# Stacked attention: other PSUM banks for scores and turned scores, and sums turned in 32-blocks by VectorE

## The edit

The scores of both halves get banks of their own (0 and 1, 2 and 3), so a half's scores wait for the maxima of the same half one batch earlier. The turned scores of both halves share banks 4 and 5, so they wait for the exponential of the half before. The parts of the maxima are turned, copied and placed one batch ahead instead of two (`turn_peaks(b + 1)` after `turned(b, 0)`, `take_peaks(b + 1)` between the two exponentials). In the three attentions without mask and bias (`grouped`), ScalarE's copy of the sums and TensorE's two transposes of them are gone: VectorE transposes the sums in blocks of 32 by 32 out of PSUM, inverts, multiplies in two instructions, and transposes the results, again in blocks, so that they come out with channels on the partitions. The transposes and copies ahead of the output projection are gone for these three. Columns of some weights are reordered on the host to match.

```diff
-        def attention_out(wo, bias=None, gem=None):
-
-
-            output["next"] = {"wo": wo, "bias": bias, "gem": gem}
+        def attention_out(wo, bias=None, gem=None, turned=True):
+
+            output["next"] = {"wo": wo, "bias": bias, "gem": gem, "turned": turned}

         def out_tensor(pe):
             if output["here"] is None:
                 return
+            gem, turned = output["here"]["gem"] is not None, output["here"]["turned"]
+            if not turned:
+                for h in range(2):
+                    for i in range(HB):
+                        last = pe.transpose(by_batch(h)[:, i], normed[:, HB * h + i], ident)
+                    last.then_inc(pe_done, P.step(f"ctxT{h}"))
             for h in range(2):
+                if gem:
+                    pe.wait_ge(vec_done, V.after(f"unshifted{h}"))
+                elif not turned:
+                    pe.wait_ge(act_done, A.after(f"ctx{h}"))
+                results = normed if turned and not gem else resultsT
                 for i in range(HB):
-                    last = pe.transpose(by_batch(h)[:, i], normed[:, HB * h + i], ident)
-                last.then_inc(pe_done, P.step(f"ctxT{h}"))
-            for h in range(2):
...
+            grouped = mask is None and bias is None
+            done_grouped = B * stages_so_far["grouped"]
+            done_turned = done - done_grouped
+            stages_so_far["grouped"] += grouped
...
+            def sums_bank(b):
+                return 6 + b % 2 if grouped else 6
+
+            def peaks_bank(b):
+                return 7 - b % 2 if grouped else 7
...
-                        if b or h:
-                            pe.wait_ge(half_max, 2 * (done + b) + h)
+                        if b:
+                            pe.wait_ge(half_max, 2 * (done + b) + h - 1)
+                        elif h == 1:
+                            for v in made:
+                                pe.wait_ge(vec_done, V.after(v))
                         for t in range(2):
...
-                                last = pe.matmul(by_batch(t)[:, i], tile_of(query_stack, t, HB * h + i, b),
+                                last = pe.matmul(by_batch(2 * h + t)[:, i], tile_of(query_stack, t, HB * h + i, b),
                                                  tile_of(key_stack, t, HB * h + i, b), start=alone,
...
                     def turn_peaks(b):

                         pe.wait_ge(peaks_split, done + b + 1)
-                        if b == 1:
-                            pe.wait_ge(peaks_copied, done + 1)
-                        pe.matmul(psum[0:PARTS * H, 6, 2 * T:3 * T], peak_parts[:], ident16[:], start=True,
+                        if b:
+                            pe.wait_ge(peaks_copied, done + b)
...
+                        pe.matmul(psum[0:PARTS * H, peaks_bank(b), 2 * T:3 * T], peak_parts[:], ident16[:], start=True,
                                   stop=True).then_inc(peaks_turned, 1)
...
                     def turned(b, h):

                         if h == 0:
                             pe.wait_ge(peaks_placed[b % 2], 32 * ((done + b) // 2 + 1))
-                        if b:
+                        if b or h:
                             if bias is None:
-                                pe.wait_ge(half_probs, 2 * (done + b) + h - 1)
+                                pe.wait_ge(half_probs, 2 * (done + b) + h)
                             else:
-                                pe.wait_ge(turned_biased, 2 * (done_biased + b) + h - 1)
-                        elif h == 0:
+                                pe.wait_ge(turned_biased, 2 * (done_biased + b) + h)
+                        else:
                             pe.wait_ge(vec_done, V.after("clear"))
                         for i in range(HB):
                             for t in range(2):
-                                last = pe.matmul(by_batch(2 + 2 * h + t)[:, i],
+                                last = pe.matmul(by_batch(4 + t)[:, i],
                                                  tile_of(key_stack, t, HB * h + i, b, stack_rows + PARTS),
                                                  tile_of(query_stack, t, HB * h + i, b, stack_rows + PARTS),
                                                  start=True, stop=True)
...
                     def weigh(b, h):

-                        if h == 0 and b:
+                        if h == 0 and grouped:
+                            if b >= 2:
+                                pe.wait_ge(sums_taken, done + b - 1)
+                            pe.wait_ge(peaks_copied, done + min(b + 2, B))
+                        elif h == 0 and b:
                             pe.wait_ge(sums_taken, done + b)
-                        if b == 0 or h == 1:
...
-                                last = pe.matmul(psum[LAT * i:LAT * i + 2 * (HD + 1), 6, h * T:(h + 1) * T],
-                                                 values[:, b, HB * h + i, (HD + 1) * t:(HD + 1) * (t + 2)],
+                                last = pe.matmul(psum[LAT * i:LAT * i + 2 * (HD + 1), sums_bank(b), h * T:(h + 1) * T],
+                                                 values[:, b, 2 * i + h if grouped else HB * h + i, (HD + 1) * t:(HD + 1) * (t + 2)],
                                                  probsT[:, HH * h + HB * t + i], start=t == 0, stop=t == 1)
                         last.then_inc(half_summed, 1)
...
                     def turn_sums(b):

                         pe.wait_ge(sums_taken, done + b + 1)
+                        pe.wait_ge(peaks_copied, done + min(b + 3, B))
                         if b:
                             pe.wait_ge(results_made, done + b)
...
                     for b in range(2):
                         scores(b, 0)
                         scores(b, 1)
-                        turn_peaks(b)
+                    turn_peaks(0)
                     for b in range(B):
-                        more = b + 2 < B
                         turned(b, 0)
-                        if more:
+                        if b + 1 < B:
+                            turn_peaks(b + 1)
+                        if b + 2 < B:
                             scores(b + 2, 0)
                         if b:
                             weigh(b - 1, 1)
-                        if more:
+                        turned(b, 1)
+                        if b + 2 < B:
                             scores(b + 2, 1)
-                        turned(b, 1)
-                        if b:
+                        if b and not grouped:
                             turn_sums(b - 1)
                         weigh(b, 0)
-                        if more:
-                            turn_peaks(b + 2)
                     weigh(B - 1, 1)
-                    turn_sums(B - 1)
+                    if not grouped:
+                        turn_sums(B - 1)

...
-                        act.copy(peaksT[0:PARTS * H, b % 2], psum[0:PARTS * H, 6, 2 * T:3 * T]).then_inc(peaks_copied, 1)
+                        act.copy(peaksT[0:PARTS * H, b % 2], psum[0:PARTS * H, peaks_bank(b), 2 * T:3 * T]).then_inc(
+                            peaks_copied, 1)
...
                         act.activation(flat(probsT[:, heads]),
-                                       banks(2 + 2 * h, 2) if bias is None else flat(biased_scores[:, heads]),
+                                       banks(4, 2) if bias is None else flat(biased_scores[:, heads]),
                                        ACT.Exp, scale=scale if bias is None else 1.0).then_inc(half_probs, 1)
...
                     act.preload_act_table(ACT.Exp)
                     take_peaks(0)
-                    take_peaks(1)
                     for b in range(B):
                         exponential(b, 0)
-                        if b:
+                        if b + 1 < B:
+                            take_peaks(b + 1)
+                        if b and not grouped:
                             take_sums(b - 1)
                         exponential(b, 1)
-                        if b + 2 < B:
-                            take_peaks(b + 2)
...
-                    take_sums(B - 1)
+                    if not grouped:
+                        take_sums(B - 1)
...
-                        vec.tensor_reduce(out, psum[:, 0:2, :].rearrange("p t (i k) -> p t i k", k=T), AXIS_X,
+                        vec.tensor_reduce(out, psum[:, 2 * h:2 * h + 2, :].rearrange("p t (i k) -> p t i k", k=T), AXIS_X,
                                           ALU.max).then_inc(half_max, 1)
...

+                    def normalise_grouped(b):
+
+                        sums = flat(small_sums).rearrange("p (h k c) -> p h k c", h=2, c=LAT)
+                        recs = row_rec[:].rearrange("p (h k t) -> p h k t", h=2, t=2)
+                        scaled = scaled_sums.rearrange("p (k h t d) -> p h k t d", h=2, t=2, d=HD)
+                        vec.wait_ge(half_summed, 2 * (done + b) + 2)
```

(101 more changed lines are left out.)

6 lines of the change are left out of this document (3 added, 3 removed).

## The program it belongs to

```python
def _L0_xattn_ref(query, key, value, ...):
    ...
    scores = jnp.einsum('bthd,bshd->bhts', wq, wk) / jnp.sqrt(jnp.float32(DH))
    probs = jax.nn.softmax(scores, axis=-1)
    attn = jnp.einsum('bhts,bshd->bthd', probs, wv)
    attn = attn.reshape(b, t, d)
    return attn @ wo_w.T + wo_b
# L2: values are exp(p*log(v) - z_max); the result is exp((z_max + log(attn)) / p) - shift, then @ Wout.T
# L3 attention: scores outside a sparse causal mask are -inf; L3 cross-attention: scores + slope[h] * -|q - k|
```

## Baseline

| what | value |
|---|---|
| time, median of 3 runs (lowest to highest) | 927.9 us (926.19 to 930.4) |
| profiled execution: time; span | 929.87 us; 927.7 us |
| busy: TensorE matmul (PE), VectorE (DVE), ScalarE (ACT) | 581.5, 536.2, 357.0 us |
| mean granted TensorE clock; in the stretch 340 to 375 us (L1 cross-attention) | 0.673; 0.55 |
| row maxima, L745, DVE: mean of one, count, idle before them | 1,224 ns, 80, 96.8 us (after PE, L509) |
| exponentials, L639, ACT (from PSUM): mean of one, count | 1,024 ns, 64 |
| weighing, L553, PE: idle before it | 5.2 us |

### Its profile

How to read it: one execution, slowest core, us unless ns; L and a number is a source line. 1 busy time by engine, 2 the same in 40 slices (tenths; PEclk the granted TensorE clock), 3 DMA queues, 4 the chain that set the end, 5 groups by cost and what they waited for, 6 DMA issues and landing times. The chain is left out here.

```text
span 927.7 us, 13387 instructions
## 1 busy us (share of the span) xinstructions
PE 581.5 (63%) x5182; PEld 318.8 (34%) x5182; DVE 536.2 (58%) x1126; ACT 357.0 (38%) x625; POOL 142.1 (15%) x101
## 2 busy tenths in 40 slices
PE   5989773784641449445555449599962786279723
PEld 2354451452311325222333235343340344034412
DVE  4777736655587556584000456467762686567467
ACT  2167642555472324353222325433321233223423
POOL 2874201000101100100000000016610000400030
PEclk9799975566685755755555655689985568655575
DMA  9200013000000210000000310000003000400000
GB/s 379 121 1 1 1 38 104 4 4 0 0 1 0 90 53 4 2 0 1 1 2 1 101 42 5 1 1 0 0 23 118 3 3 8 134 2 3 3 0 23
DMA packets 20157, 29.65 MB, mean 32 GB/s; under 512 B 3774, under 2 KB 15614, under 8 KB 19454
## 3 DMA queue, kind: packets, MB, share of 16 engines
q1 hardware_dynamic: 13614, 20.93, 6.4%
q10 hardware_dynamic: 6480, 7.87, 2.6%
HBM read 11.56 MB, written 0.52 MB: 13 GB/s over the span
## 5 line engine op out<-in xcount | busy, mean ns | idle before, releaser
L745 DVE TENSOR_REDUCE row_max<-psum 128x8 f32<-128x1024 f32 x80 | 97.9, 1224 | 96.8 <-PE psum L509 96.8
L639 ACT ACTIVATE probsT<-psum 128x1024 f32<-128x1024 f32 x64 | 65.5, 1024 | 42.8 <-PE psum L535 42.2
L509 PE MATMUL psum<-scratch 48*128 48x128 bf16 x640 | 48.5, 303 | 42.8 <-DMA scratch<-scratch 21.7
L553 PE MATMUL psum<-probsT,values 128*18 128x128 f32 x1024 | 62.1, 386 | 5.2 <-DVE probsT L780 3.3
L1971 PE MATMUL psum<-normedT_padded,weights_L 128*128 128x512 f32 x128 | 61.3, 623 | 0.0
L1802 PE MATMUL psum<-scratch,weights_L 128*32 128x8 f32 x1016 | 37.8, 212 | 37.0 <-ACT scratch L1828 37.0
L710 POOL TENSOR_TENSOR scratch<-scratch 128x1024 bf16<-128x1024 f32 x5 | 10.6, 2120 | 314.3 <-ACT scratch L621 314.3
L509 PEld LDWEIGHTS psum<-scratch 48*128 48x128 bf16 x640 | 29.5, 131 | 80.9 <-issue 49.8
L1773 DVE TENSOR_TENSOR residual<-residual,psum 128x1024 f32<-128x1024 f32 x1 | 1.2, 1222 | 82.8 <-PE psum L1815 82.8
L535 PE MATMUL psum<-scratch 51*128 51x128 bf16 x640 | 47.3, 296 | 0.0
L1828 ACT ACTIVATE scratch<-psum 128x8 f32<-128x8 f32 x128 | 22.7, 177 | 59.1 <-PE psum L1802 56.2
(11 more groups left out here) (328 smaller groups left out, 1234.5 us busy)
## 6 DMA issues: line engine op xcount, KB each, us to landing
scratch<-scratch SPq DMA_DIRECT2D x30, 128.0 KB
scratch<-scratch ACTq DMA_DIRECT2D x30, 128.0 KB
scratch<-scratch SPq DMA_DIRECT2D x60, 64.0 KB
scratch<-scratch ACTq DMA_DIRECT2D x60, 64.0 KB
weights_L<-in_L SPq DMA_DIRECT2D x1, 3160.0 KB, 19.1
weights_L<-in_L SPq DMA_DIRECT2D x1, 2561.0 KB, 24.7
weights_L<-in_L SPq DMA_DIRECT2D x1, 1958.0 KB, 13.2
weights_L<-in_L SPq DMA_DIRECT2D x1, 1476.0 KB, 6.8
```

Of the source, the lines that this page charges most:

```text
L509: last = pe.matmul(by_batch(t)[:, i], tile_of(query_stack, t, HB * h + i, b), tile_of(key_stack, t, HB * h + i, b), start=alone, stop=alon ...
L553: last = pe.matmul(psum[LAT * i:LAT * i + 2 * (HD + 1), 6, h * T:(h + 1) * T], values[:, b, HB * h + i, (HD + 1) * t:(HD + 1) * (t + 2)], ...
L639: act.activation(flat(probsT[:, heads]), banks(2 + 2 * h, 2) if bias is None else flat(biased_scores[:, heads]), ACT.Exp, scale=scale if b ...
L745: vec.tensor_reduce(out, psum[:, 0:2, :].rearrange("p t (i k) -> p t i k", k=T), AXIS_X, ALU.max).then_inc(half_max, 1)
```

## Timing with the edit

New time over old: 0.9714, so faster.

The kernel after takes 899.94 us (median of 4 runs, 898.98 to 902.24) against 927.05 us for the kernel before beside it: a ratio of 0.9714 (95% interval 0.9692 to 0.9736), 27.1 us less. The prediction was 921.5 us, with a range of 907 to 934.

The account below looks back on a forecast made before the run. A ring of TensorE work and split maxima was taken to bound batches. Per plain attention 2.0, 0.7 and 1.3 us gained less 1.6 give -2.4 us, eaten in L0; L3 about 2; in all -6 to -7: 921.5 us, range 907 to 934.

Parts of the forecast that it names:

- the wait that the prediction named: In L1's steady batch, TensorE's 0.33 us standstill for the first half's maxima goes; batch from 5.36 to 5.03 us.
- the starts: At the start of each plain attention, a gain of about 0.7 us.
- L3's two attentions: The masked attention and the one with bias in L3 gain about 2 us together.
- the granted clock: TensorE's clock in L1's steady batch, given as 0.55; the 5.03 us estimate names no change of it.
- The drain: At the end of an attention's batches, the last step, 3.1 us before, grows by 1.6 us.
- the transfer: Maxima sent one batch ahead keep a batch at 4.7 us or more, hardly binding in steady state.
- VectorE's load: About 1 us more work per batch, covered by idle time in L1 and L2; in L0 it eats the gain.
- The projection's gain: Before the output projection of each plain attention, missing transposes and copies save 1.3 us.

## Looking back

### Why the prediction was too small

Here a plain attention is one without mask and bias (the cross-attentions of L0, L1 and L2); its start runs from the first scores to the first exponential, its end from the first exponential of the last batch to the first addition of the projection, and a step goes from one batch's first exponential to the next one's.

**The main cause.** The gain comes from giving the scores of the two halves banks of their own: alone they save 33.7 us, more than the 27.1 of the whole change. With these banks alone the kernel before takes 893.7 instead of 927.45 us (ratio 0.9654, 0.9612 to 0.9696); with one pair of score banks put back, the kernel after takes 927.6 us (ratio 1.0008). The rest of the change is worth something else beside old banks than beside new ones. The new order saved 7.6 us with the old banks (927.45 to 919.8) and costs 10.8 us with the new ones (893.7 to 904.6). VectorE's turning gives back about 4.6 us by the medians (904.6 to 899.9), which isn't clear of the spread of the runs. So the whole change lies 6.2 us above the banks alone.

The Trainium skill, "PSUM — Partial Sum Buffer", section "Summary: rules for kernel authors", says that what reads PSUM while a matmul runs should target a different bank. No run here breaks this rule; the kernels keep to it by waiting. With one pair of banks the second half's scores at the start of L1 stood 1.32 us for the maxima of the first, with two pairs the maxima of two halves ran in 2.36 us without a stop.

**The direction was right, and the wait that the prediction named, scores standing for maxima, was the one that went.** Two terms failed: the starts, and L3's two attentions with the granted clock in their batches. In the plain attentions' steady batches the size of the wait was nearly right: 0.33 us a batch, or 2.0 us for six, were forecast. The six steps before the last took 2.9 us less in L0 (34.26 to 31.39), 3.3 in L1 (32.16 to 28.84) and 3.4 in L2. In L0 the granted clock was 0.50 before and after; with one pair of score banks put back into the kernel after, these six steps of L0 took 33.46 us, also at 0.50. At an unchanged clock the second pair thus gives 2.1 us, or 0.34 us a batch.

**The start, forecast as a gain of about 0.7 us per plain attention, gave 2.5 us in each of them and 4.7 to 4.8 us in L3's two, 17.1 us in all.** With L3, which comes next, this is the term that was most mis-sized. Before the first turned scores lay four halves of scores, maxima and two splits in single file: in L1 9.86 us, from 327.96 to 337.82. The prediction sized the wait from a batch in the middle, where TensorE has other work between the halves and stands 0.33 us. At the start it has none, and the same wait is 1.32 us. The banks alone took 10.8 us from the five starts; the other 6.4 come with the order, by which the first turned scores no longer stand behind the second batch's maxima. The plain starts ran at half clock before and after; in L3's the mean clock rose from 0.50 to 0.68 (masked) and 0.66 (bias).

**L3's two attentions, forecast to gain about 2 us together, gained 18.5 us** (71.80 to 63.49 and 76.50 to 66.27 us from the start to the first addition). 9.5 us of it are the starts and 9.0 the batches, and in the batches most of the gain came with the granted clock. Before, the masked attention's steady batch took 7.40 us at half clock, and one near the end 5.87 us at full clock. After, one took 7.13 us at a mean clock of 0.54, and two at full clock 5.43 and 6.09 us. So at half clock the gain is 0.27 us, close to the 0.33 us of the prediction, and at full clock none is clear. With bias a batch took about 7.6 us before, all at half clock, and 6.09 us at full clock after.

**The prediction held the granted clock at its level of before, and that step failed.** The mean granted clock in the batches rose from 0.61 to 0.78 in the masked attention, from 0.50 to 0.73 with the bias, and in L1 from 0.52 to 0.65; with the banks alone in L1 to 0.79. Batches of L1 with the banks alone took 4.56 and 4.95 us at half clock at first and 4.08 us at full clock, against 5.36 us before, so both the banks and the clock have a share. The rise isn't tied to the new banks: with the new order alone and the old banks the clock in the attention with bias was 0.80, and its batches took 45.68 us, nearly as little as after (45.17; before 50.78). What made the clock rise stays open: no run changed it by itself.

**The drain was right.** A transfer of the maxima one batch ahead was forecast to hold a batch at 4.7 us or more and to lengthen the last step by 1.6 us. The last step grew by 1.8 us in L0 and L1 (in L1 from 2.92 to 4.73 us) and by 1.0 us in L2. A step of L1 takes 4.80 us on average, though single ones took 4.43 us, so 4.7 us is no hard floor. The prediction was wrong that the transfer hardly matters before the drain: the turned scores wait for it at the starts and in many batches (31.7 us in sum), where with the banks alone, maxima two batches ahead, a batch can fall to 4.08 us. But the transfer isn't the only limit. With its second half issued on another queue the kernel took 900.3 us, no less; in the batches TensorE then stood for VectorE's transposes before turning the next maxima (1.14 us in one of L1). How the 12.3 us that the order costs in the batches divide between transfer, VectorE and clock stays open.

**VectorE's load was sized right, but not what it does.** About 1 us more a batch was forecast, 0.8 was measured (1.36 against 0.54 us). It was to eat the gain of L0, where VectorE has more to do. Yet L0 gained 5.0 us from the first scores to the first addition (56.88 to 51.89), no less than L1 (4.5) and L2 (4.3).

**The projection's gain,** forecast at 1.3 us each, showed as 1.5 us at the end of L0 and 0.5 in L1, and not at all in L2 (0.6 us longer). The clock stands against it there: L1's end ran at a mean clock of 1.00 before and 0.73 after, L2's at 0.78 and 0.50. Between the kernels without and with VectorE's turning the three ends differ by 3.4 us, near the forecast 3.9.

### What to carry to other kernels

A wait that a steady batch hides down to a third of a microsecond can be four times as long at the start of each stage: count it there too, with the number of stages. When one buffer serves a producer and a consumer in turn, a second buffer is worth trying by itself, before order and division of work are changed with it. A stretch costed at a throttled clock should get a second sum at the full clock, since a change that moves TensorE's pauses can move the clock as well.

### What was not expected of the hardware

TensorE's granted clock rose while its busy time fell. With the same 438 matmul records in the batches of L1, the kernel before was busy 30.64 of 35.08 us (87%) at a mean clock of 0.52, the one with the new banks alone 23.66 of 29.73 us (80%) at 0.79. The 16 matmuls of one weighing took 1.06 us at the lower level and 0.63 us at the higher, and within one attention both occur. A higher clock did not always shorten a batch: in L1 after, steps took 4.77 us at a mean clock of 0.53 and 4.85 us at 1.00.

Moving one of two transfers to a second queue took its issue, 0.70 us, out of the line only in part: the starts shortened by 0.4 to 0.5 us. The Trainium skill, "Trainium Kernel Development and Optimization", section "Key Constraints", says that issuing DMAs from several engines at once saves only the time of issuing them; the trace agrees, in that no more than the issue was saved.
